# Two Swin blocks around a pair of dynamic convolutions: the relative table of the last block ordered earlier in a step, and the second norm's transposes put ahead of the weighting

### Which function is being tuned?

```python
xw = window_partition(roll(layernorm(x) * g1 + b1, -shift))       # windows of N tokens, 96 channels
q, k, v = split(xw @ qkv_w + qkv_b)                                # 6 heads of 16
attn = q * scale @ k.T + rel_bias_table[REL_IDX] + ATTN_MASK       # mask: -100 across the shift's borders
out = softmax(attn) @ v
x1 = x + roll(window_merge(out @ proj_w + proj_b), shift)
h = gelu((layernorm(x1) * g2 + b2) @ mlp_w1 + mlp_b1)
return x1 + h @ mlp_w2 + mlp_b2
```

### Which lines change?

`order_rel` moves from the end of step 8 on TensorE to a place ahead of `attend(8, 0)`, and `add_masks` on VectorE from behind `add_bias(9, 0)` to ahead of `attention_out(8)`; the wait for the masks goes to the transposes of the attention output of quad 8 instead of quad 9. In steps 2 to 11 of the first block and 2 to 14 of the last (`STEADY`), `xn2_transposed(k - 1)` moves from behind the three `weigh` calls to ahead of them, and waits, for all quads but the last, until ScalarE has copied the first of the three transposed probabilities, which share bank 1 with it.

```diff
--- before.py
+++ after.py
@@ -310,6 +310,7 @@
     CHUNKS_OF_HIDDEN = HIDDEN // P
     FINAL = QUADS - 1
     MASKS_AT = 8
+    STEADY = range(2, QUADS - 1)
     EARLY = 2
     UPPER_PLACED = 9
     FULL = N == SLOT
@@ -526,7 +527,7 @@
 
         def att_transposed(j):
             pe.wait_ge(att_done, j + 1)
-            if j == MASKS_AT + 1:
+            if j == MASKS_AT:
                 later.wait_for_masks(pe)
             if from_image:
                 pe.wait_ge(x_copied, min(j + 4, QUADS))
@@ -545,6 +546,8 @@
 
         def xn2_transposed(j):
             pe.wait_ge(xn2_done, j + 1)
+            if j < FINAL:
+                pe.wait_ge(pt_copied, SLOTS * (j + 1) + 1)
             transpose_quad(xn2_bank, xn2, TOKENS, shape.tiles(j)).then_inc(xn2_t_done, 1)
 
         def hidden(j, i):
@@ -602,6 +605,8 @@
                 take_y(k - 3)
                 later.front_on_pe(pe, banks[1], 1)
                 later.blocks_on_pe(pe, banks[0])
+            if k == MASKS_AT:
+                later.order_rel(pe, banks[6])
             if here:
                 attend(k, 0)
             if k == -1:
@@ -621,11 +626,13 @@
             if here:
                 attend(k, 1)
                 attend(k, 2)
+                if k in STEADY:
+                    xn2_transposed(k - 1)
                 for s in range(SLOTS):
                     weigh(k, s)
             if k == QUADS and from_image:
                 keep_warm(4, banks[2])
-            if prev:
+            if prev and k not in STEADY:
                 xn2_transposed(k - 1)
             if k == QUADS and to_image:
                 pe.wait_ge(y_placed, UPPER_PLACED)
@@ -654,8 +661,6 @@
                 hidden(k - 1, 2)
             if here:
                 project(k)
-            if k == MASKS_AT:
-                later.order_rel(pe, banks[6])
 
         def keep_warm(n, free):
 
@@ -1003,6 +1008,8 @@
                 finish(k - 2)
             if ahead and from_image:
                 copy_x(k + 3)
+            if k == MASKS_AT:
+                later.add_masks(dve, banks[6])
             if here:
                 attention_out(k)
             if k == -1 and not from_image:
@@ -1012,8 +1019,6 @@
                 add_bias(k + 1, 0)
             if k == -1 and not from_image:
                 weights.fold2(dve, banks[6])
-            if k == MASKS_AT:
-                later.add_masks(dve, banks[6])
             if k == QUADS + 2:
                 later.blocks_on_dve(dve, banks[0])
             if k == QUADS - 2:
```

### Where does the old version spend its time?

The page is one execution under the profiler, slowest core; times in us unless marked ns, Lnnn a source line. Parts: engine busy times, 40 slices in busy tenths (PEclk is TensorE's granted clock), DMA queues, the critical chain, the costliest instruction groups (busy, mean ns, idle before and its releaser), DMA issues.

```text
span 477.6 us, 15694 instructions; the slowest of 8 cores (474.6 to 477.6 us)
## 1 busy us (share of the span) xinstructions
PE 450.9 (94%) x6459; PEld 317.6 (67%) x6459; DVE 356.5 (75%) x1254; ACT 313.4 (66%) x540; POOL 286.9 (60%) x413
## 2 busy tenths in 40 slices
PE   6689999999997999998999988999999999999996
PEld 4366677676774677645344466878777787877774
DVE  7878778887767777524546899888888888888762
ACT  1367777878774678564263456777777777778871
POOL 5568688855643643228077469777777777766331
PEclk9999999999997999999999999999999999999999
DMA  5513800000000000026052000000000000000000
GB/s 126 145 13 93 175 7 3 1 2 3 1 3 2 2 1 3 2 51 162 1 145 69 1 3 1 15 15 15 15 15 16 14 15 15 14 15 15 15 14 25
DMA packets 15322, 14.93 MB, mean 31 GB/s; under 512 B 10160, under 2 KB 14036, under 8 KB 14932
## 3 DMA queue, kind: packets, MB, share of 16 engines
q1 hardware_dynamic: 11884, 11.08, 9.1%
q0 software_dynamic: 1536, 2.50, 2.1%
q10 hardware_dynamic: 1832, 0.37, 0.5%
HBM read 6.38 MB, written 2.41 MB: 18 GB/s over the span
## 4 chain that ended last, share of the span: by engine, by line
PE 78%; DVE 9%; POOL 5%; issue 3%; ACT 2%; DMA 1%; SPq 1%; ACTq 0%; POOLq 0%; DVEq 0%
PE bank L567 14%; PE bank L577 12%; PE bank L522 7%; PE bank L512 7%; PE bank L425 6%; PE bank L499 5%; PE bank L487 4%; PE bank L470 4%; PE bank L543 4%; PE bank L477 4%; PE bank L1592 3%; PE bank L1187 2%; PE bank L534 2%; POOL last_rstd L774 1%; SPq L169 1%
## 5 line engine op out<-in xcount | busy, mean ns | idle before, releaser
L782 POOL TENSOR_TENSOR first_prob<-first_prob,first_row_max 128x512 f32<-128x512 f32 (+1 forms) x39 | 38.6, 993 | 42.1 <-DVE first_row_max L936 41.8
L782 POOL TENSOR_TENSOR last_prob<-last_prob,last_row_max 128x392 f32<-128x392 f32 x48 | 40.6, 850 | 23.4 <-DVE last_row_max L936 23.4
L774 POOL TENSOR_TENSOR last_rstd<-last_moments,minus_half 98x8 f32<-98x8 f32 (+1 forms) x19 | 27.7, 1457 | 36.9 <-DVE last_moments L882 36.9
L774 POOL TENSOR_TENSOR first_rstd<-first_moments,minus_half 128x8 f32<-128x8 f32 (+2 forms) x17 | 22.2, 1308 | 34.7 <-DVE first_moments L882 34.7
L567 PE MATMUL bank<-last_xn_t,last_w 128*128 128x392 f32 x96 | 41.0, 516 | 1.2 <-ACT last_xn_t L675 1.2
L805 POOL TENSOR_SCALAR last_xn<-last_x_all,last_moments,last_rstd 98x96 f32<-98x96 f32 x56 | 39.9, 722 | 1.5
L1701 POOL DMA_DIRECT2D conv_down<-conv_front x48 | 23.8, 504 | 26.6 <-ACT conv_front L1212 26.3
L567 PE MATMUL bank<-first_xn_t,first_w 128*128 128x512 f32 (+1 forms) x78 | 38.6, 586 | 1.0 <-ACT first_xn_t L675 1.0
L577 PE MATMUL bank<-last_w,last_hid_t 128*98 128x96 f32 x384 | 36.9, 253 | 0.0
L577 PEld LDWEIGHTS bank<-last_w,last_hid_t 128*98 128x98 f32 x384 | 34.6, 167 | 1.8 <-issue 0.2
L675 ACT ACTIVATE last_prob_t<-bank 128x392 f32<-128x392 f32 x48 | 22.2, 502 | 19.6 <-PE bank L512 19.6
(11 more groups left out here) (227 smaller groups left out, 1181.1 us busy)
## 6 DMA issues: line engine op xcount, KB each, us to landing
conv_down<-conv_front SPq DMA_DIRECT2D x48, 50.8 KB, 2.4
conv_down<-conv_front POOLq DMA_DIRECT2D x48, 50.8 KB, 2.2
conv_w_hyper<-L_Wh SPq DMA_DIRECT2D x2, 1188.0 KB, 11.7
y<-last_y SPq DMA_DIRECT2D x16, 147.0 KB
first_x_all<-x SPq DMA_DIRECT2D x1, 1392.0 KB, 7.9
first_x_all<-x SPq DMA_DIRECT2D x1, 768.0 KB, 7.9
first_w<-L_w ACTq DMA_DIRECT2D x2, 144.0 KB
last_w<-L_w SPq DMA_DIRECT2D x2, 144.0 KB
```

What stands on the lines that cost most here:

```text
L774: last = pool.tensor_tensor(rstd[:, norms, 0:n], moments[:, 5, norms, 0:n], minus_half[0:TOKENS, norms, 0:n], ALU.pow)
L782: pool.tensor_tensor(logits, logits, row_max[:, s, 0:2 * n].unsqueeze(2).to_broadcast([P, 2 * n, N]), ALU.subtract).then_inc(sub_done, 1)
```

### What were the times without the change?

| | |
|---|---|
| median of 3 runs | 507.67 us (479.29 to 551.96) |
| profiled execution | 479.35 us |
| its span on the slowest core | 477.6 us (all cores 474.6 to 477.6) |
| busy, share of the span | TensorE 94%, VectorE 75%, ScalarE 66%, GpSimd 60% |
| chain that ended last, by engine | TensorE 78%, VectorE 9%, GpSimd 5% |
| TensorE's longest wait from 120 to 180 us | 2.8 us, at L470 for VectorE's L930 |
| granted clock, 149 to 152 us and 152 to 156 us | 0.50 and 0.58 (1.00 from 156 on) |
| one quad's four transposes (L425) in the chain, first block | 0.57 us behind the weighting, 0.44 us behind a product of the hidden layer |

### Faster or slower?

The kernel now needs 1.2% less time.

The changed kernel takes 473.19 us (median of 5 runs) against 479.29 us before; without the disturbed runs, one of these five among them, the ratio is 0.9876, 95% interval 0.9858 to 0.9893. The profiled execution took 472.39 us, with a span of 470.6 us on its slowest core. So the kernel is 1.2% faster, 6 us.

A forecast was written before the change was run, and what follows sets the result against it. TensorE was taken to bound the kernel, busy all through the middle steps except at step 8. 479.3 - 6.0 (ordering product and masks) - 1.0 (second norm's transposes) = 472.3 us, range 468.5 to 476.8.

The forecast's parts named there:

- That the masks would fit: Between normalise2(7) and attention_out(8), masks of about 2.0 us fit VectorE's 1.49 us wait, made 0.85 us longer; nothing comes later.
- The gain of moving the ordering product and the masks: Step 8 to key(10) on TensorE: 2.8 us idle and 3.1 us of slow running removed, about 6.0 us gained.
- The gain of moving the second norm's transposes ahead of the weighting: In 23 steps, 0.57 us may become 0.44, up to 3 us; new waits for xn2 leave 1 us net.
- The way to the other side: Transposes wait in every first-block step and 0.3 us in each of the last: 7 us lost, 480.3 us.

### Why was the prediction right, and where a term was mis-sized?

**The time.** The forecast was 472.3 us, in a range of 468.5 to 476.8, a ratio of 0.985 and a change within 2% as the likeliest; measured were 473.19 us and 0.9876. A gain of 7.0 us was forecast and 6 us came.

**The main cause.** Most of the gain comes from one place, step 8 of the first block: VectorE no longer stops there for the last block's table, which a product on TensorE puts in order and to which VectorE adds masks. With the ordering product and the masks moved alone, and the transposes left where they were, the kernel took 474.11 us, against 479.26 before and 473.19 with the whole change. Before, VectorE stood idle for 4.6 us until this ordering product, the last product of the step, was done, and then spent 1.95 us on the table and its masks, while TensorE came to wait 2.8 us for VectorE; the next quad's maximum started 7.18 us behind its bias, where it is 0.72 us now. Three steps around this place took 47.94 us on the median core before and 43.28 us with this move alone, and 14.14 x 3 + 0.85 = 43.27, three plain steps and the ordering product, is what they should take. The product and the masks were always moved together, so how much of this each of the two moves is worth is not shown.

**That the masks would fit.** The prediction put the masks into VectorE's 1.49 us wait for the weighting (TensorE's product of probabilities and values), made longer by the ordering product ahead of it, and said that neither attention_out, VectorE's next work, nor the next maximum would come later. Right: 0.94 us of that wait is left behind the masks, with the 0.44 us of transposes which now stand ahead of the weighting.

**The gain of moving the ordering product and the masks, about 6.0 us as 2.8 of idle time and 3.1 of slow clock.** This was the mis-sized term. The sum was read off the slowest core of one profile, where the excess was 5.96 us (49.24 against 43.28). On the median core it was 4.66 us, and the ratio with this move alone, 0.9903, is 4.6 us. Cores differ in how long the clock stays down after the same wait: on one, the second product of the MLP (1.98 us at full clock) took 3.32 us after it, on another 2.35, and one core kept its full clock. The split was also wrong as a cause. TensorE's idle time does lower the clock: with seven products that nobody reads put into the wait, the clock stayed at 1.00 where it had been 0.50. But the kernel then took 478.23 us against 479.26, and the three steps 47.38 us against 47.94. One core of the kernel before shows the same without any edit: its clock stayed at 1.00 behind the 2.8 us wait, and its three steps took 47.38 us too. So the clock by itself cost 0.6 us on the median core and up to 1.9 on the slowest two, and the remaining 4.1 us (47.38 - 43.28) are VectorE's backlog. On the core that kept its clock nearly all of it is the 2.8 us wait and a next step that took 15.22 us instead of 14.15, with a wait of 0.7 us for xn2, which VectorE makes for the second norm's transposes. The Trainium skill, page "TensorE: Matmul & The Clock Gate", section "Part 1: The HAM clock gate", describes two states of the gate, of which the idle one passes half of the pulses, 1.2 instead of 2.4 GHz. The trace agrees: 0.50 granted after the wait, and 1.99 us for two key products instead of 0.86.

**The gain of moving the second norm's transposes ahead of the weighting: up to 3 us saved in 23 steps, 1 us of it left behind new waits for xn2.** Right in size. A step with the transposes ahead of the weighting is 0.13 to 0.14 us shorter, in both blocks (14.15 to 14.01, 12.09 to 11.96), and the new waits for xn2 came nearly where forecast: 0.79 us in step 11 (forecast 0.8), about 0.3 in step 10 and 0.15 in step 9, none in step 8 (forecast a tenth or two in each of the three). These are 1.2 us, so on TensorE nearly 1.8 us should be left; on top of the first move the plain times give 474.11 - 473.19 = 0.9 us, from two ratios whose intervals overlap a little. That the forecast of 1 us is met so closely is in part luck.

**What the prediction did not see: the two parts depend on each other.** It summed them. The transposes moved alone, with the masks where they were, made the kernel slower, 482.54 us against 479.26. VectorE's backlog from step 8 then makes xn2 late in step 9, and the weighting, which had run ahead of the transposes in that time, waits behind them. On most cores TensorE idles a second time there for 0.9 to 1.1 us, and the three steps around the place take 48.97 us instead of 47.94. On one core the clock had stayed at 1.00 after the first wait; TensorE reached the transposes early, idled 2.3 us, and only then did the clock fall: the step took 21.44 us. The time is that of the slowest core, so such a core sets it. The median of the cores' spans hardly moved (476.3 us against 475.9): without the other move the new waits use up the 0.13 us a step.

**The way to the other side.** The fear was a new wait for xn2 in every step of the first block and of 0.3 us in each of the last, 7 us in all, from a loop through VectorE. It did not come: on the median core steps 3 to 6 took 14.01 to 14.08 us and a step of the last block 11.96. attention_out comes about 0.45 us later, behind the 0.44 us of transposes, and in the last block VectorE takes that out of its wait for the scores (3.5 us in all before, 0.0 after).

### What carries over to other kernels?

One-off work for a later stage belongs in a wait that recurs on the engine which does it, and its input must be issued ahead of that wait: here a product of 0.85 us on TensorE, issued at the start of a step and not at its end, with the masks behind it, took 4.6 us away. After a stall, look at which engine is behind before pricing the slow clock. Here the clock was worth 0.6 us of 4.7 on the median core, because VectorE's backlog would have stopped TensorE anyway. And every early wait in an engine's list is a wait of all that stands behind it, so a reordering that gains 0.13 us a step must be tried in the steps in which its input is late.

### What did the runs show of the hardware?

- A cost of about 0.13 us at full clock for each change of tile shape on TensorE fits all three orders that were run. In the order attend (the transposes of the probabilities), second norm's transposes, weighting, scores there are two changes, 14.01 us a step; with the second norm's transposes between weighting and scores three, 14.15; with the weighting cut by them four, 14.27. The same in the last block: 11.96, 12.09 and 12.22 us. The Trainium skill, page "TensorEngine Tiling (Array Packing)", section Key Properties, says that changing the tiling mode drains TensorE; the three orders agree with it.
- The same wait of 2.8 us brought the clock to half on seven of the eight cores in one execution, for different times (the second product of the MLP, 1.98 us at full clock, took from 1.98 to 3.35 us after it), and on the eighth not at all. With seven products put into the wait, the granted clock was 1.00 on all eight cores from 145 to 165 us. With the transposes moved alone, one core kept 1.00 through the first wait; a second wait of 2.3 us began 6 us after the first had ended, and the clock was then 0.62 from 156 to 160 us, 0.50 until 165 and 0.78 until 170.
